# One graph-transformer layer: angle products in two halves of the TensorE array, weights turned ahead of the launch, and each attention pass's first units begun in the pass before

## The diff under test

- The angles of K are made for two tiles at once: one unit is now one head of two tiles. Each matmul has 64 rows and 256 columns, and the two heads stand in the two row halves of the array (`tile_position`) and write different banks. The angles of Q likewise take 64 rows for each head, the two heads in turn, with as many columns as before. The K-by-V product follows the new meaning of a unit.
- The weights are laid out ahead of the launch so that they arrive turned. The transposes of them on TensorE go; ScalarE and VectorE split `w_raw` in SBUF in one instruction of 1024 columns in place of two of 512 out of PSUM.
- A K-phase projection bank is read by ScalarE and VectorE one step later; the order of pieces and output products in the Q phase is new and it has seven steps, not eight. ScalarE's wait ahead of a K tile's sine is on the low features and no longer on the product; VectorE has the wait on the product.
- The angles, rounding and remainder of the first two K units of the next pass are made at the end of this one.

```diff
-        K_PLAN = [[("p", 0, 0, 0, 6)], [("p", 0, 0, 6, 12)], [("p", 0, 0, 12, 18)], [("p", 0, 0, 18, MM)],
-                  [("p", 0, 1, 0, 6)], [("p", 0, 1, 6, 12)], [("p", 0, 1, 12, 18)], [("p", 0, 1, 18, MM)],
-                  [("p", 0, 2, 0, 12)], [("p", 0, 2, 12, MM), ("w", 1, 0)],
-                  [("w", 1, 1), ("n", 0)], [("w", 2, 0), ("w", 2, 1)]]
-        Q_PLAN = [[("p", 1, 0, 0, 12)],
-                  [("p", 1, 0, 12, MM)],
-                  [("p", 1, 1, 0, MM)],
-                  [("p", 1, 2, 0, MM), ("o", 0)],
-                  [("n", 1), ("p", 2, 0, 0, MM)],
-                  [("p", 2, 1, 0, 12), ("o", 1)],
-                  [("p", 2, 1, 12, MM), ("v", 0), ("w", 0, 0)],
-                  [("p", 2, 2, 0, MM), ("v", 1), ("w", 0, 1), ("v", 2), ("o", 2)]]
-        START = [("w", 1, 0), ("w", 1, 1), ("w", 2, 0), ("w", 2, 1), ("w", 0, 0), ("w", 0, 1),
-                 ("p", 1, 0, 0, MM), ("p", 1, 1, 0, MM), ("p", 1, 2, 0, MM), ("n", 1),
+        K_PLAN = [[("p", 0, 0, 0, 5)], [("p", 0, 0, 5, 10)], [("p", 0, 0, 10, 15)], [("p", 0, 0, 15, 20)],
+                  [("p", 0, 0, 20, MM)],
+                  [("p", 0, 1, 0, 5)], [("p", 0, 1, 5, 10)], [("p", 0, 1, 10, 15)], [("p", 0, 1, 15, 20)],
+                  [("p", 0, 1, 20, MM)], [("p", 0, 2, 0, 12)], [("p", 0, 2, 12, MM)]]
+
+        Q_PLAN = [[("p", 1, 0, 0, 12), ("n", 0)],
+                  [("p", 1, 0, 12, MM), ("p", 1, 1, 0, 12)],
+                  [("p", 1, 1, 12, 18), ("out", 0, 0), ("p", 1, 1, 18, MM), ("p", 1, 2, 0, 12), ("out", 0, 1),
+                   ("p", 1, 2, 12, MM)],
+                  [("n", 1), ("p", 2, 0, 0, MM), ("o", 0), ("w", 1)],
+                  [("p", 2, 1, 0, 8), ("out", 1, 0), ("p", 2, 1, 8, 16), ("out", 1, 1), ("p", 2, 1, 16, MM)],
+                  [("p", 2, 2, 0, 12), ("o", 1), ("w", 0)],
+                  [("v", 0), ("out", 2, 0), ("p", 2, 2, 12, MM), ("v", 1), ("out", 2, 1), ("k",), ("v", 2), ("o", 2),
+                   ("w", 2)]]
+        START = [("p", 1, 0, 0, MM), ("p", 1, 1, 0, MM), ("p", 1, 2, 0, MM), ("n", 1),
                  ("p", 2, 0, 0, MM), ("p", 2, 1, 0, MM), ("p", 2, 2, 0, MM), ("v", 0), ("v", 1), ("v", 2)]
...
+            def w_high(j, m, again=False):
+                raw_ready(act, j, m, again)
+                nc.scalar.activation(wt[:, m, 0, :, :].rearrange("p k n -> p (k n)"), w_raw[:, m, :], ACT.Copy
+                                     ).then_inc(s_whi[m], 1)
...
-                for t in range(NT + 2):
-                    if t < NT:
-                        rounded(t, TR, 512)
+                for t in range(NT + 3):
+                    if 2 <= t < NT:
+                        rounded(j, t, TR, 512)
                     if 0 < t <= NT:
                         k = (t - 1) % 2
                         if t - 1 >= 2:
-                            act.wait_ge(s_kv, j * NT + t - 2)
+                            act.wait_ge(s_kl, j * NT + t - 2)
+                        else:
+                            act.wait_ge(s_out, j * 6 + 5 + k)
                         sincos(t - 1, TR, 512, kf[k][:, 1, :], kf[k][:, 0, :])
-                    for piece in K_PLAN[t]:
+                    for piece in K_PLAN[t - 1] if t > 0 else ():
                         read(j, piece)
...
                     for piece in Q_PLAN[i]:
-                        read(j, piece)
+                        if piece[0] == "out":
+                            if i < 6:
+                                q_sincos(2 * i + piece[2])
+                        elif piece[0] == "k":
+                            for n in range(2):
+                                rounded(j + 1, n, TR, 512)
+                        else:
...
+            def w_low(j, m, again=False):
+                dve.wait_ge(s_whi[m], (2 if again else 1) if j is None else j + AHEAD[m] + 1)
+                nc.vector.tensor_tensor(wt[:, m, 1, :, :].rearrange("p k n -> p (k n)"), w_raw[:, m, :],
+                                        wt[:, m, 0, :, :].rearrange("p k n -> p (k n)").bitcast(F32), ALU.subtract
+                                        ).then_inc(s_wlo[m], 1)
...
-                for t in range(NT + 2):
-                    if t < NT:
-                        remainder(t, TR, 512)
+                for t in range(NT + 3):
+                    if 2 <= t < NT:
+                        remainder(j, t, TR, 512)
...
+                        if piece == ("v", 2):
+
+                            dve.wait_ge(s_vl, j * 3 + 6)
+                            for n in range(2):
+                                remainder(j + 1, n, TR, 512)
...
-                if kind == "w":
-                    m, b = piece[1:]
-                    if b == 0:
-                        pe.wait_ge(s_raw[m], 16 if j is None else j * 16 + 32)
-                    for k in range(4):
-                        ins = nc.tensor.transpose(bank[:, k * P:(k + 1) * P],
-                                                  w_raw[:, m, (4 * b + k) * P:(4 * b + k + 1) * P], ident[:, :])
-                    ins.then_inc(s_gen, 1)
-                elif kind == "p":
...
+            def k_angles(j, pair):
+
+                free_fea(j, UNIT[2 * pair])
+                free_fea(j, UNIT[2 * pair + 1])
+                for a, (pk, pr) in enumerate(PASSES):
+                    for i in range(2):
+                        t = 2 * pair + i
+                        for h in range(2):
+                            rows = slice(DH * h, DH * h + DH)
+                            ins = nc.tensor.matmul(fea[UNIT[2 * pair + h] % 3][0:TR, i * M:(i + 1) * M],
+                                                   kt[rows, pk, t * TR:(t + 1) * TR],
+                                                   bd[rows, pr, h * M:(h + 1) * M],
+                                                   start=(a == 0 and i == 0), stop=(a == 2),
+                                                   tile_position=(DH * h, 0), skip_group_check=True)
+                            if a == 2 and i == 1:
+                                ins.then_inc(s_fea, 1)
+
+            k_angles(0, 0)
             with pe.Fori(0, JP) as j:
-
-                pe.wait_ge(s_lo[1], j * 3 + 3)
-                def k_angles(t):
-                    free_fea(j, UNIT[t])
-                    for a, (pk, pr) in enumerate(PASSES):
-                        ins = nc.tensor.matmul(fea[UNIT[t] % 3][0:TR, :], kt[:, pk, t * TR:(t + 1) * TR],
-                                               bd[:, pr, :], start=(a == 0), stop=(a == 2))
-                    ins.then_inc(s_fea, 1)
-
-                k_angles(0)
                 for t in range(NT + 2):
-                    if t + 1 < NT:
-                        k_angles(t + 1)
...
-                        for h in range(2):
+                        for i in range(2):
                             for a, (pv, pk) in enumerate(((vh, kh), (vh, kl), (vl, kh))):
-                                ins = nc.tensor.matmul(acc[h][0:DV, :], pv[:, s, h, :],
-                                                       pk[s % 2][:, :, h * M:(h + 1) * M],
-                                                       start=(s == 0 and a == 0), stop=(s == NT - 1 and a == 2))
+                                ins = nc.tensor.matmul(acc[s % 2][0:DV, :], pv[:, s - s % 2 + i, s % 2, :],
+                                                       pk[s % 2][:, :, i * M:(i + 1) * M],
+                                                       start=(s < 2 and i == 0 and a == 0),
+                                                       stop=(s >= NT - 2 and i == 1 and a == 2))
                         ins.then_inc(s_kv, 1)
                     for piece in K_PLAN[t]:
                         do(j, piece)
-
-                def angles(c, h):
+                    if t % 2 == 0 and t + 2 < NT:
+                        k_angles(j, t // 2 + 1)
...
-                    for m in range(2):
-                        n = NT + 4 * c + 2 * h + m
-                        free_fea(j, UNIT[n])
-                        for a, (pr, pq) in enumerate(PASSES):
-                            ins = nc.tensor.matmul(fea[UNIT[n] % 3][:, 0:size],
-                                                   bd[:, pr, h * M + m * P:h * M + m * P + P], qt[:, pq, o:o + size],
-                                                   start=(a == 0), stop=(a == 2))
-                        ins.then_inc(s_fea, 1)
+                    pe.wait_ge(s_lo[0], j * 3 + 3 + c + 1)
+                    n = NT + 4 * c + 2 * m
+                    free_fea(j, UNIT[n])
+                    free_fea(j, UNIT[n + 1])
+                    for a, (pr, pq) in enumerate(PASSES):
+                        for h in range(2):
+                            rows = slice(DH * h, DH * h + DH)
+                            ins = nc.tensor.matmul(fea[UNIT[n + h] % 3][:, 0:size],
+                                                   bd[rows, pr, h * M + m * P:h * M + m * P + P],
+                                                   qt[rows, pq, o:o + size],
```

(150 more changed lines are left out.)

24 lines of the change are left out of this document (10 added, 14 removed).

## The program it belongs to

```python
def _phi(x, rf, m):
    norms_sq = jnp.sum(x * x, axis=-1, keepdims=True)
    proj = jnp.einsum('bhtd,md->bhtm', x, rf)            # the angles
    scale = jnp.exp(-norms_sq * 0.5) / math.sqrt(m)
    return jnp.concatenate([jnp.cos(proj), jnp.sin(proj)], axis=-1) * scale

Q, K, V = (heads(wq), heads(wk), heads(wv))              # heads(w): x @ w.T, split in 16 heads
Qf, Kf = _phi(Q, rf, m), _phi(K, rf, m)
KV = jnp.einsum('bhnd,bhnv->bhdv', Kf, V)
QKV = jnp.einsum('bhnd,bhdv->bhnv', Qf, KV)
Z = jnp.maximum(jnp.einsum('bhnd,bhd->bhn', Qf, jnp.sum(Kf, axis=2))[..., None], 1e-06)
out = (QKV / Z).transpose(0, 2, 1, 3).reshape(B, T, D)   # then out @ wo.T

xn = _layernorm(x)
x = x + gnn(xn, ...) + mix(xn, ...)
x = x + ffn(_layernorm(x), ...)
```

## Baseline

| | us |
|---|---|
| median of 3 runs | 1711.15 (1710.19 to 1711.88) |
| profiled execution, its own time | 1713.92 |
| profiled execution, span | 1712.1 |
| busy in the span: TensorE, its weight loads, VectorE, ScalarE | 1450.3, 1184.0, 993.9, 742.4 |
| mean granted TensorE clock | 0.931 |

### Its profile

How to read it: one execution, slowest core, us unless ns; L and a number is a source line. 1 busy time by engine, 2 the same in 40 slices (tenths; PEclk the granted TensorE clock), 3 DMA queues, 4 the chain that set the end, 5 groups by cost and what they waited for, 6 DMA issues and landing times. The chain is left out here.

```text
span 1712.1 us, 29461 instructions
## 1 busy us (share of the span) xinstructions
PE 1450.3 (85%) x9818; PEld 1184.0 (69%) x9819; DVE 993.9 (58%) x1988; ACT 742.4 (43%) x1161; POOL 143.3 (8%) x248
## 2 busy tenths in 40 slices
PE   1887887849999999999999999999939983679994
PEld 1676776637796878869788796877828763556662
DVE  5776766734738466473754737557356563655553
ACT  2323232233646555555564645646420003545453
POOL 3343433400000000000000000000010000000000
PEclk9899899968999999999999999999969996899997
DMA  4212222160001000000000000000064445412221
GB/s 130 79 59 83 66 63 84 59 207 5 25 1 39 12 27 25 27 25 0 27 25 27 25 0 27 25 27 25 4 200 148 145 138 162 138 44 77 77 77 48
DMA packets 48898, 106.16 MB, mean 62 GB/s; under 512 B 15137, under 2 KB 29387, under 8 KB 48484
## 3 DMA queue, kind: packets, MB, share of 16 engines
q1 hardware_dynamic: 48868, 105.79, 19.5%
HBM read 73.93 MB, written 31.85 MB: 62 GB/s over the span
## 5 line engine op out<-in xcount | busy, mean ns | idle before, releaser
L1003 PE MATMUL a_psg<-a_x,a_wt 128*128 128x500 f32 (+1 forms) x1872 | 400.2, 365 | 14.5 <-DVE a_x L868 12.4
L1003 PEld LDWEIGHTS a_psg<-a_x,a_wt 128*128 128x128 f32 x1872 | 322.2, 195 | 73.7 <-issue 17.7
L879 DVE SCALAR_TENSOR_TENSOR a_r<-a_u,a_psf 125x512 f32<-125x512 f32 (+2 forms) x176 | 110.6, 628 | 183.0 <-ACT a_u L765 182.8
L367 DVE TENSOR_SCALAR n_ohs<-n_iotas,n_edget 125x1256 bf16<-125x1256 int16 x236 | 129.5, 549 | 66.6 <-issue 51.4
L765 ACT ACTIVATE a_u<-a_psf,a_cround 125x512 f32<-125x512 f32 (+2 forms) x176 | 112.8, 645 | 121.0 <-PE a_psf L1071 104.3
L1085 PEld LDWEIGHTS a_psa<-a_kv,a_qf 128*125 128x125 f32 x1280 | 145.3, 189 | 1.9
L1085 PE MATMUL a_psa<-a_kv,a_qf 128*125 128x65 f32 x1280 | 145.1, 271 | 0.0
L454 PE MATMUL n_psa<-n_ohd,n_ohs 125*128 125x75 bf16 x2320 | 107.8, 208 | 36.5 <-DVE n_ohd L370 32.5
L454 PEld LDWEIGHTS n_psa<-n_ohd,n_ohs 125*128 125x128 bf16 x2320 | 95.4, 104 | 43.8 <-DVE n_ohd L370 42.0
L274 ACT ACTIVATE n_sums<-n_psa 125x375 f32<-125x375 f32 x100 | 43.0, 482 | 179.0 <-PE n_psa L460 169.4
L1333 PE MATMUL o_pso<-o_wt,o_oh 128*125 128x512 f32 x480 | 117.0, 404 | 3.9 <-DVE o_oh L1262 3.9
(11 more groups left out here) (266 smaller groups left out, 2265.7 us busy)
## 6 DMA issues: line engine op xcount, KB each, us to landing
f_araw<-at_scr SPq DMA_DIRECT2D x12, 610.4 KB
at_scr<-n_at SPq DMA_DIRECT2D x50, 122.1 KB
n_xin<-in_x_dram SPq DMA_DIRECT2D x12, 500.0 KB
o_of<-o_scr SPq DMA_DIRECT2D x12, 500.0 KB, 15.1
o_x<-in_x_dram SPq DMA_DIRECT2D x12, 500.0 KB
f_xin<-x_scr SPq DMA_DIRECT2D x12, 500.0 KB
a_wraw<-in_wk_dram SPq DMA_DIRECT2D x10, 512.0 KB, 3.6
a_wraw<-in_wv_dram SPq DMA_DIRECT2D x10, 512.0 KB, 3.6
```

The costliest lines, as they stand in the source:

```text
L367: nc.vector.tensor_scalar(oh_s[par][:, h, :], iota_s[:, :], edge_t[:, 0, bass.ds(c, 1)], None, ALU.is_equal)
L879: nc.vector.scalar_tensor_tensor(out=r, in0=u, scalar=ROUND, in1=fea[UNIT[n] % 3][0:rows, 0:size], op0=ALU.subtract, op1=ALU.subtract).the ...
L1003: ins = nc.tensor.matmul(bank[:, 0:size], wt[:, m, pw, k, :], xa[:, px, k, o:o + size], start=(n == 0), stop=(n == MM - 1))
```

## Forecast, written ahead of the run

TensorE was taken to bound the attention stage, in the K phase until VectorE's 2.93 us a tile binds. The sum was 1711 - 97 + 15 - 2 = 1627 us; predicted 1628 us, 1604 to 1664 in 8 of 10 cases.

## On the chip

Run time went down by 1.3%.

The changed kernel takes 1687.95 us (1686.78 to 1695.28), the kernel before 1711.44 us beside it: a ratio of 0.987, 95% interval 0.984 to 0.990, or 23.5 us faster. The forecast was 1628 us, 83 us faster, with 1604 to 1664 as its range.

The account below looks back on a forecast made before the run.

Parts of the forecast that it names:

- K angles in halves take 26 us off: K phase: 80 tiles at about 0.65 us are 52 us; if both array halves run together, 26 go.
- Q angles in halves take 28 us off: Q angles: 52.6 us (500-column groups) plus about 14 (250-column); 33 go at most, about 28 with series filling taken off.
- All 24.8 us of weight transposes go: TensorE's weight transposes, 48 banks of four in eight passes, take 24.8 us; all of it goes.
- Beginning two units earlier takes away 18 us of the 28.2 us wait: TensorE waits 28.2 us for the first low features of a pass; starting two units earlier removes some 18.
- 15 us come back: Deduction from 97 us of savings: VectorE caps a K tile's gain, and the new order leaves some waits; about 15 us.
- The cap of 0.5 us on a tile: K phase: a tile comes every 3.44 us, VectorE's own work repeats every 2.93, so gain is capped near 0.5 us.
- The start of the stage gives 2 us: Start of the attention stage: without transposes it gives about 2 us.
- The doubt named in the forecast: K angles have twelve loads for two tiles, replacing six matmuls; if the halves' loads don't overlap, K's 26 us stay.
- Its alternative of 1666 us: If the array halves don't overlap at all, only about 45 us go, giving 1666 us.
- The way to no gain: Pairs need two of three angle banks; ScalarE and VectorE run in turn; 10 us more a pass, about 1710 us.

## Review

### Why the prediction was wrong

**The main cause.** The forecast of 83 us booked 54 us for making the angle products in two halves of the array. With both put back on all 128 rows the kernel took 1691.1 us against 1688.0 for the changed one: the halves are worth 3 us in the time and, at equal clock, about 11. Two things of like size took the rest, here as estimates from the rows. About 28 us was price: two halves save TensorE 0.4 us for a pair of K tiles and not 0.65, and 0.27 us for a group of Q angles and not 0.68, as changing between halves and the whole array opens gaps. About 16 us was hidden: the forecast counted work that TensorE sheds as time, but for 40 of the 98.8 us of a pass, from the last V pieces through the K phase, VectorE now sets the pace. It is busy for 38.56 of 40 us and finishes a tile every 2.92 us, while TensorE waits for its low features and its scaled output (11.4 and 13.1 us in all). With the K angles alone put back on all 128 rows the kernel took 1687.7 us against 1688.0, with the K phase at 28.03 us against 27.94.
VectorE's pace is not the whole of the shortfall. TensorE was idle for 4.1 us of a pass before (busy 97.37 of 101.50) and is idle for 3.7 now (95.11 of 98.80), so a faster VectorE alone could give at most some 30 us in eight passes, an estimate from these rows, and 60 were missing.

Point by point, with the passes compared at the full clock. A fall is a stretch in which TensorE's granted clock is 0.5 (1.2 GHz in place of 2.4). A pass without one took 101.5 us before and would take about 97.2 after (worked out from passes of 98.8 us with one and 100.4 us with two), 4.3 us a pass or 34 us in eight; what takes from these 34 stands in the last two points.

- *K angles in halves take 26 us off.* Wrong. They take nothing off that shows. Two things lie behind it. The price on TensorE was too high: a pair of tiles took about 1.4 us on TensorE and takes 0.9 plus gaps, 0.4 us less for a pair where the forecast had 0.65; that is 16 us in eight passes, not 26. And what was left of it fell where VectorE paces: once the low features were halved, TensorE's own K phase was 26.88 us, so 27.94 leaves room for only 1.06 us.
- *Q angles in halves take 28 us off.* The direction was right and the size wrong. With them put back on the whole array the kernel took 1693.2 us, 5 us more; at equal falls of the clock a pass is 1.2 us longer (100.0 against 98.8), 10 us in eight. The step that failed here, and in part for K, was that two halves cost half. A group of six matmuls of 500 columns and its neighbours lose only 0.27 us and one of 250 columns nothing, with a gap at each change between halves and the whole array. The Trainium skill says in TensorE: Matmul & The Clock Gate, Part 3, that matmuls in different row groups run at the same time; the trace agrees (six 500-column matmuls start to finish in 0.96 us, against 1.52), and it shows idle gaps of about 0.35 us ahead of the loads besides.
- *All 24.8 us of weight transposes go.* Half right. Of 24 a pass, sixteen transposes in the Q phase cost 1.7 us a pass when they were put back, 14 us in eight; eight at the end of a pass, in the stretch that VectorE paces, cost nothing.
- *Beginning two units earlier takes away 18 us of the 28.2 us wait.* The row was misread: only 11.5 of the 28.2 us stood ahead of the first product of a pass, the part that an earlier start acts on, and 16.7 us stood in the middle of the K phase. The first fell by 4.9 us, to 6.6, and the second by 11.9, to 4.8, where the later reading of the banks and the new order are at work. A wait of 13.1 us for the scaled output came beside them, on the same VectorE queue. Moving one weight split of 1.2 us out of that queue took this second wait away; the kernel gained 5 us, and 11 at equal falls of the clock. What the early units, the new order and the later reading of the banks are worth together is what the other terms leave of 34 us, about 10 us; no run took them alone.
- *15 us come back.* The cap of 0.5 us on a tile was read rightly: the pitch is 2.92 us, as VectorE's own 2.93 said. The error is where it was put in the sum. It was booked as a small deduction from savings counted in full, when it should have bounded all that TensorE sheds between the end of one pass and the tenth tile of the next: K angles, eight transposes and the early units together. Taken alone, the 0.33 us a tile booked for the K angles fits under 0.5. What made the cap bind is that the change also moved the squared norms and ten projection matmuls out of the K phase, into the Q phase, where TensorE has no time to spare (busy 39.88 of 40 us from 660 to 700 us) and which grew by 2.8 us.
- *The start of the stage gives 2 us.* Right: the first K-by-V product stands 2.4 us earlier (418.0 against 420.3).
- *The clock was not in the sum.* TensorE fell to 1.2 GHz where it costs time 9 times in seven passes before and 11 times after (one stretch of double length counted twice), at about 1.5 us each: 0.4 us a pass, some 3 us. It matters more for reading the experiments. With 1.9 us a pass of extra transposes in the Q phase the kernel took 1689.2 us against 1688.0, and a fall 36 us into the pass was absent in six passes of seven.
- *Nor was the end of the stage.* Behind the eighth pass the last store now waits for VectorE to finish two K units and a weight split of a ninth pass that is never finished. It goes out 4.4 us after its data is ready and not 0.2, and of the 32.0 us gained up to there 26.7 are left at the next stage's first load.

The doubt named in the forecast, that the loads of the halves might not overlap, did not come true as told. Twelve loads of 64 rows go by in 0.77 us and twelve of 128 rows in 1.61. Its alternative of 1666 us, with no overlap at all, was still 22 us too low, because it kept the transposes and the early start at full price. The way to no gain, three angle banks too few for pairs, isn't seen: TensorE's loads of K angles waited 2.4 us in all for VectorE to free an angle bank.

### What to carry to other kernels

When work leaves the busiest engine, go through the loop stretch by stretch and write beside each the next engine's own pitch; count a saving only down to that pitch, and take the minimum for the whole stretch, not term by term. Before booking a wait, look where in the loop each part of it stands. Before splitting the array, price the group together with the series ahead of it and behind it, since the gaps stand there. Before believing that a piece of work was free, compare passes with the same number of clock falls.

### What was not expected of the hardware

- Changing between matmuls on two row halves and on the whole array leaves TensorE's loads idle for about 0.35 us on either side. Each side costs about 0.1 us of time (3.53 against 3.43 us ahead, 1.47 against 1.37 behind; between, 0.89 us against 1.36).
- Apart from those near a pass's start, every fall of the clock between the first and last K-by-V start of a trace, in the kernel before, the changed one and all six variants (58 in all), began between 0.6 us ahead of and 1.9 us behind the end of a series of twenty matmuls of two columns (the squared norms), with TensorE recorded as busy all through the 4 us ahead of it (99.5% or more). In a pass that is at 34 and at 69 to 72 us before, at 35 to 38 and 59 to 64 us in the changed kernel and its variants. The other falls of the changed kernel stand at 93 to 97 us of a pass, behind TensorE's waits at its end, and cost nothing that shows (98.77 us without one, 98.80 with). The Trainium skill says in TensorE: Matmul & The Clock Gate, Part 1, that the clock goes by how busy the array has been. Here the recorded busy time doesn't tell a fall: it is full ahead of each of the 58. No run left those series out, so it is not shown that they cause the falls, nor why of two passes with the same instructions one has one fall and the next two.
